# Context products ahead of the first tile's tripling, and two tiles turned a chunk later, in a gather-and-interaction kernel

**Trace summary.** The page is one execution under the profiler, slowest core; times in us unless marked ns, Lnnn a source line. Parts: engine busy times, 40 slices in busy tenths (PEclk is TensorE's granted clock), DMA queues, the critical chain, the costliest instruction groups (busy, mean ns, idle before and its releaser), DMA issues.

```text
span 439.9 us, 9453 instructions
## 1 busy us (share of the span) xinstructions
PE 414.6 (94%) x4072; PEld 387.6 (88%) x4072; DVE 194.0 (44%) x266; ACT 141.9 (32%) x189; POOL 250.9 (57%) x232
## 2 busy tenths in 40 slices
PE   0967999999997999999999999999999999999987
PEld 0844589799996999999999999999999999999977
DVE  1781376193424642475047704581547334533100
ACT  3333215520641144323243423332332343202221
POOL 5777777787777877787778777777720000000000
PEclk9985599999998699999999999999999999999999
DMA  7950371336125530654154514461245105510000
GB/s 244 379 177 7 95 196 25 63 77 189 21 54 134 160 77 9 170 135 106 16 136 106 163 22 102 116 184 23 55 130 162 17 9 160 139 34 1 1 1 0
DMA packets 36224, 42.85 MB, mean 97 GB/s; under 512 B 23294, under 2 KB 27109, under 8 KB 36054
## 3 DMA queue, kind: packets, MB, share of 16 engines
q1 hardware_dynamic: 28246, 38.95, 31.2%
q0 software_dynamic: 7296, 1.88, 4.6%
q10 hardware_dynamic: 640, 1.42, 0.9%
HBM read 13.62 MB, written 0.00 MB: 31 GB/s over the span
## 4 chain that ended last, share of the span: by engine, by line
PE 87%; POOL 3%; DMA 3%; ACT 2%; issue 1%; SPq 1%; DVE 1%; ACTq 0%
PE h1t_ps L724 44%; PE top_ps L769 16%; PE gram_ps L759 8%; POOL rows_sb L337 3%; PE work_ps L823 3%; PE top_ps L786 3%; PE work_ps L842 3%; PE gram_ps L737 2%; PE h1t_ps L872 2%; PE top_ps L778 1%; PE top_ps L779 1%; SPq L254 1%; DMA rows_sb<-tbl,ids_sb 1%; DMA source_sb<-x_sb 1%; PE work_ps L747 1%
## 5 line engine op out<-in xcount | busy, mean ns | idle before, releaser
L337 POOL DMA_INDIRECT rows_sb<-tbl,ids_sb x228 | 250.7, 1100 | 71.8 <-issue 69.2
L724 PE MATMUL h1t_ps<-w_sb,prods 117*128 117x128 f32 x1736 | 215.4, 280 | 3.3 <-DVE prods L577 3.2
L724 PEld LDWEIGHTS h1t_ps<-w_sb,prods 117*128 117x128 f32 x1736 | 203.6, 194 | 9.2 <-DVE prods L577 3.6
L577 DVE TENSOR_TENSOR prods<-source_sb,x_sb 117x512 f32<-117x512 f32 x64 | 59.2, 956 | 69.8 <-PE h1t_ps L724 40.0
L769 PE MATMUL top_ps<-gram,w_sb 128*128 128x128 f32 x624 | 71.1, 275 | 1.4 <-ACT gram L370 1.4
L769 PEld LDWEIGHTS top_ps<-gram,w_sb 128*128 128x128 f32 x624 | 70.3, 192 | 1.5 <-ACT gram L370 1.5
L370 ACT ACTIVATE gram<-gram_ps 128x1280 f32<-128x1280 f32 x32 | 39.6, 1237 | 60.0 <-PE gram_ps L759 60.0
L577 DVE TENSOR_TENSOR prods<-source_sb 117x1024 f32<-117x1024 f32 x64 | 58.2, 952 | 0.0
L359 ACT ACTIVATE h1t_sb<-h1t_ps 128x512 f32<-128x512 f32 x31 | 18.5, 597 | 93.5 <-PE h1t_ps L724 93.5
L759 PE MATMUL gram_ps<-spread,h1t_sb 32*128 32x80 f32 x1024 | 37.1, 283 | 1.4 <-ACT h1t_sb L359 1.4
L759 PEld LDWEIGHTS gram_ps<-spread,h1t_sb 32*128 32x128 f32 x1024 | 32.3, 190 | 5.5 <-ACT h1t_sb L359 1.8
(11 more groups left out here) (76 smaller groups left out, 258.5 us busy)
## 6 DMA issues: line engine op xcount, KB each, us to landing
source_sb<-x_sb SPq DMA_DIRECT2D x154, 156.0 KB
rows_sb<-tbl,ids_sb POOLq DMA_INDIRECT x228, 4.4
hot_near<-hot_ids SPq DMA_DIRECT2D x6, 512.0 KB, 5.4
w_sb<-w SPq DMA_DIRECT2D x1, 2496.0 KB, 18.3
apart_sb<-thrice_sb SPq DMA_DIRECT2D x112, 19.5 KB
source_sb<-x_sb SPq DMA_DIRECT2D x22, 78.0 KB
prods<-hot_ids SPq DMA_DIRECT2D x2, 640.0 KB, 7.8
prods<-hot_ids SPq DMA_DIRECT2D x2, 512.0 KB, 9.3
```

Of the source, the lines that this page charges most:

```text
L337: pool.indirect_dma_start(rows_sb[t % 2][:, f, :], None, tables[f], bass.IndirectOffsetOnAxis(ap=ids_sb[:, t, f:f + 1], axis=0))\
L577: dve.tensor_tensor(to[0:ROWS, k:k + many, :], part[0:ROWS, low:low + many, :], one.to_broadcast([ROWS, many, CHUNK]), ALU.mult).then_inc( ...
L724: last = pe.matmul(h1t_ps[n % 2][:, g, :], at, w0_sb[0:rows_of(k), k, :], start=(k == 0), stop=(k == NP - 1))
```

**Old kernel.**

| what | before |
|---|---|
| timed, median of 3 | 441.25 us |
| profiled execution, its own time | 441.69 us |
| its span in the profile | 439.9 us |
| TensorE busy | 414.6 us (94%) |
| GpSimd busy | 250.9 us (57%) |
| ScalarE busy | 141.9 us (32%) |
| VectorE busy | 194.0 us (44%) |
| granted TensorE clock, 28 to 30 us, 30 to 32, 32 to 54 | 1.00, 0.61, 0.50 |
| granted clock, 54 to 56 us, 56 to 136 | 0.92, 1.00 |
| granted clock, 136 to 140 us, 140 to 148, 148 to 152, 152 to 156 | 0.96, 0.50, 0.76, 1.00 |
| TensorE busy in 28 to 30 us, in 136 to 140 us | 0.00 of 2.00, 1.18 of 4.00 us |
| gathers of the first 45 us, from issue to landing | 2.2 us at least, 5.6 median, 7.3 at most |

**Reference program.**

```python
# 1024 samples, 39 fields, tables of 1,000 to 125,000 rows x 16
e = stack([tbl_f[ids[:, f]] for f in range(39)], axis=1)              # (1024, 39, 16)
h1 = einsum('bfd,bqd,hfq->bhd', e, e,  W0.reshape(128, 39, 39))
h2 = einsum('bfd,bqd,hfq->bhd', e, h1, W1.reshape(128, 39, 128))
z  = sum(concatenate([h1, h2], axis=1), axis=2)                        # (1024, 256)
h  = relu(concatenate([z, dense_ctx], axis=1) @ W_top1 + b_top1)       # dense_ctx: (1024, 16)
h  = relu(h @ W_top2 + b_top2)
y  = h @ W_top3                                                        # (1024, 1)
```

**Modification.** The context products and their copies are interleaved with the first look-ups, on TensorE and on ScalarE, so that all four are done before the first tile is tripled; the bias has a load of its own, issued behind the first table. All four lots of the first tile are copied by ScalarE. Tile 2's tripling moves behind the chunk's last copies in chunk n = 5, and its four turns go to chunk n = 6; tile 3 is tripled in two parts like tile 2, at the end of n = 9, and turned in n = 10 (it was tripled in n = 8 and turned in n = 9). SyncE sends the sources of a tile's first half ahead of its first rows for the sums. The turn of the first x for `spread` goes behind the second step of the first layer instead of the fifth.

```diff
-SPLIT_TILES = 3
+SPLIT_TILES = 4
...
         def lot_slot(t, c, slot):
-            if t == 1:
-                return {(1, 2): 0, (1, 3): 1, (2, 1): 2, (2, 2): 3}.get((c, slot))
-            return slot if 1 < t < TILES - 1 and c == 1 else None
+            if HOT_EARLY <= t + 1 < SPLIT_TILES:
+                return slot if c == 2 else None
+            return slot if SPLIT_TILES <= t + 1 < TILES and c == 1 else None
...
             for t in range(TILES):                       # SyncE
                 if HOT_EARLY < t + 1 < TILES:
                     load_hot_ids(t + 1)
-                if t >= 1:
-                    bring_apart(t, 0)
                 if t < HOT_EARLY:
                     bring_seconds(t)
                 else:
                     bring_sources(t, 0)
                 if t >= 1:
+                    bring_apart(t, 0)
                     bring_apart(t, 1)
                 bring_sources(t, 1)
...
-            for to, of in ((ctx_sb, ctx_t), (wt1c_sb, w_top1c), (bt1_sb[:, :], b_top1)):
+            for to, of in ((ctx_sb, ctx_t), (wt1c_sb, w_top1c)):
                 act.dma_start(to, of).then_inc(ctx_loaded, 16)
             act.dma_start(hot_tab8_sb[:, :, :], hot_tab8).then_inc(hot_tab8_loaded, 16)
+            act.dma_start(bt1_sb[:, :], b_top1).then_inc(bias_loaded, 16)
             act.dma_start(hot_tab10_sb[:, :, :], hot_tab10).then_inc(hot_tab10_loaded, 16)
...
-            for t in range(HOT_EARLY):
-                measure_first(t)
-            act.wait_ge(ctx_loaded, 16 * 3)
+            measure_eight(0)
+            act.wait_ge(bias_loaded, 16)
             copy_given(0)
+            measure_ten(0)
+            copy_given(1)
+            measure_eight(1)
+            measure_ten(1)
+            copy_given(2)
+            copy_given(3)
             triple_part(0, False)
-            for m in range(1, M1 // 128):
-                copy_given(m)
             triple_part(0, True)
-            for lot in range(0, LOTS, 2):
+            for lot in range(LOTS):
                 copy_lot(0, lot, first_turned_ps[lot])
...
-                if t == 1 and c == 1:
-                    triple_part(t + 1, False)
-                    triple_part(t + 1, True)
...
                 if c == 1 and t >= 1:
                     relu_m1(t - 1)
+                if c == 1 and HOT_EARLY <= t + 1 < SPLIT_TILES:
+                    triple_part(t + 1, False)
+                    triple_part(t + 1, True)
...
-            for lot in range(1, LOTS, 2):                # VectorE
-                dve.wait_ge(turned, lot + 1)
-                dve.tensor_copy(x_sb[0]..., first_turned_ps[lot]...).then_inc(turned_copied, 1)
...
-                    if k == 4:                           # TensorE, first_layer1
+                    if k == 1:
                         pe.wait_ge(selected_copied, SOURCES)
                         turn_x(0)
...
+            pe.wait_ge(ctx_loaded, 16 * 2)
+            given(0)
+            given(1)
             first_eight(0)
             first_ten(0)
-            pe.wait_ge(ctx_loaded, 16 * 3)
-            given(0)
+            given(2)
+            given(3)
             first_eight(1)
             first_ten(1)
-            for m in range(1, M1 // 128):
-                given(m)
             pe.wait_ge(ident_loaded, 16)
             pe.wait_ge(given_copied, 2 * (M1 // 128))
-            pe.wait_ge(hot_picked, len(groups_first) * (HOT_EARLY - 1) + 2)
+            pe.wait_ge(hot_picked, len(groups_first) + 2)
...
                 if lots[0] is not None:
-                    pe.wait_ge(hot_picked, hot_count(t + 1))
+                    if lots[0] == 0:
+                        pe.wait_ge(hot_picked, hot_count(t + 1))
+                    else:
+                        pe.wait_ge(turned_copied, LOTS * (t + 1) + lots[0])
                     turn_lot(t + 1, lots[0], work_ps)
```

More of the change, by code:

```diff
@@ L175, in build @@
         ctx_loaded = sem("ctx_loaded")
+        bias_loaded = sem("bias_loaded")
         gathered = [sem(f"gathered{p}") for p in range(2)]
@@ L464, in measure_near, with measure_eight, measure_ten @@
                 measure(hot_near, 0, STEADY, 0)
-            def measure_first(t):
+            def measure_eight(t):
                 act.wait_ge(hot_ids_loaded[t], 16)
                 measure(first_near[t], 0, HOT, 0)
+            def measure_ten(t):
                 act.wait_ge(first_ten_loaded[t], 16)
@@ L683, in _ @@
             dve.tensor_tensor(w0_sb[:, :, :], w0ab_sb, w0ba_sb, ALU.add).then_inc(w0_ready, 1)
-            for lot in range(1, LOTS, 2):
-                dve.wait_ge(turned, lot + 1)
-                dve.tensor_copy(x_sb[0][:, :].rearrange("p (b d) -> p b d", d=D)[:, :, LOT * lot:LOT * (lot + 1)],
-                                first_turned_ps[lot][0:ROWS, :].rearrange("p (d b) -> p b d", d=LOT))\
-                   .then_inc(turned_copied, 1)
             multiply(0, range(STEPS))
```

**Outcome.** New time over old: 1.0378, so slower.

The changed kernel takes 457.42 us (median of 4 runs, 457.09 to 458.24), against 441.18 us before: a ratio of 1.0378, 95% interval 1.035 to 1.0407, so 3.8% slower. The profiled executions took 457.72 and 441.69 us, with spans of 455.9 and 439.9 us. TensorE executes the same 4072 matmuls in both.

A forecast was written before the change was run, and what follows sets the result against it. TensorE was taken to bound the kernel, losing time only where it waits or runs at half clock. Terms -6 + 5 + 4 + 12 = +15 us, less 3, on 441 us gave 453 us, range 442 to 463.

The forecast's parts named there:

- start -6: At the start, context products done earlier free the first turns at about 33 us, saving 6 us; the half clock stays.
- tile 1 +5: In tile 1, the sums' rows issued behind the sources delay the mask, the picks and a look-up: 5 us lost.
- tile 2 +4: At tile 2's handover, x is ready about 3.7 us later against the same work: 4 us lost.
- tile 3 +12: At tile 3's equally late handover, about 2 plus 5 us of waits and 4 to 5 us of half clock: 12 lost.
- allowance of 3: Over the whole sum, 3 us taken off for stalls that overlap or don't halve the clock.
- the term for the clock: Behind tile 3's waits, a clock of 0.50 for some 9 us, as after tile 2's wait before, costing 4 to 5 us.
- the strongest way to be faster: Clock up early at the start saves 5 us more; only tile 3 loses, 7 us without the clock: 437 us; faster 0.12.

**Why the prediction was right.**

The forecast was 453 us, 442 to 463, and slower; the kernel takes 457.42 us. It was a sum of four terms (start -6, tile 1 +5, tile 2 +4, tile 3 +12) less an allowance of 3, and each can be held against TensorE's marks, the starts of each tile's layer 2. That the sum came out only 4 us short owes something to luck: the start gained 4.2 us more than forecast, and the rest cost 8.2 us more.

**Main cause: tile 3 turned a chunk later.** The step: its sources get the same short lead as tile 2's, for 7 us of waits and 4 to 5 us of half clock, 12 in all. Shown, and somewhat larger: the stretch of TensorE from the layer 2 of tile 1 to that of tile 2 grew from 46.58 to 60.98 us, 14.4 us, of which 6.7 us were TensorE's two waits (2.1 for the tripling, 4.6 for the first products) and 7.7 us more busy time for the same matmuls, at a granted clock of 0.86 instead of 1.00. With tile 3 alone put back the kernel takes 443.03 us and the stretch 46.59; with tile 3's late turning alone in the kernel before it takes 454.16 us and the stretch 59.20. So the waits were sized right, and the term for the clock, 4 to 5 us, was too small: the 2.1 us wait for the tripling lowered it too (0.50 from 178 to 182 us), and only the drop behind the longer wait had been counted. With the rows for the sums put back ahead of the sources no drop followed that first wait, and the stretch took 57.59 us, 3.4 us less.

The mechanism is a chain of nearly fixed length against the work that is left. From the first source's issue to the resumed matmuls it takes 12.2 to 12.6 us (12.6 before at tile 2; 12.2 and 12.4 after at tiles 2 and 3), while TensorE in the changed kernel has 7.8 us of work left at that issue (from 189.23 to 196.99 us at tile 3). The difference, 12.4 - 7.8 = 4.6 us, is the wait. The issue instructions alone do not show this: those of the eleven sources end at 198.2 us, but the products that need the first nine start at 200.31. The Trainium skill (Perfetto Trace Analysis, DMA Instruction — HWDGE) says the data's movement is outside the interval that an issue instruction shows; the trace agrees, since VectorE still waits 4.69 us between the first source's product and that one.

**The start: right in kind, the term was too small.** The step: turns at about 33 us and 6 us gained, with the half clock of that stretch staying. Measured: turns at 31.93 us, since the last gather landed after only 2.2 us, and 10.2 us gained at tile 1's first look-up. 7.3 us of that are there when the turns start (39.27 before); the other 2.8 are clock. The step that failed is that TensorE would still idle ahead of the turns and keep the half clock: it was busy without a gap from 12 to 30 us, with 0.03 us idle in the next two, and its granted clock was 0.57 in 26 to 30 us, 1.00 in 30 to 36, 0.57 in 36 to 44 and 1.00 from there, where the kernel before had 0.50 from 32 to 54. So the first half of the strongest way to be faster, a clock that comes up early, came true in part. How much is not fixed by the start alone: in three variants with the same start the clock of 44 to 48 us was 0.50, and the gain at that look-up 8.9 to 9.1 us. Done alone, the start's part gives 436.27 us, 0.9896 of the time before (0.9859 to 0.9932).

**Tile 1: right.** The step: the rows for the sums, now issued behind the sources, hold up the mask, the pick behind it and then the look-up, 5 us. Measured 5.8: VectorE waited 4.14 us, TensorE 3.89, and the rest is the lower clock behind that. With the rows alone sent ahead of the sources again the kernel takes 450.84 us, 6.6 us less, and from the first look-up of tile 1's first chunk to the layer 2 of tile 0 behind it takes 4.91 us again instead of 10.69.

**Tile 2: right.** The step: 4 us from a handover 3.7 us later. Measured 4.4 us between the layer 2 of tile 0 and that of tile 1: 3.4 us more idle (waits of 2.12 and 4.45 us against one of 3.21) and 1.0 us of lower clock. TensorE had 7.8 us of work left at the first source's issue instead of 9.4, which with the wait of 2.1 us for the tripling makes the forecast 3.7. No run changes tile 2 alone, so this is read from the two traces.

**The allowance was wrong.** 3 us had been taken off for stalls that overlap or don't halve the clock. The five waits of 2 us and more at the three tiles came one after the other, the clock was lower behind each of them, and the last layer 2 took 10.60 instead of 8.97 us at a clock of 0.67 in 438 to 442 us. The measured sum is -10.2 + 5.8 + 4.4 + 14.4 + 1.6 = 16.0 us, the difference of the spans.

**What to carry to other kernels.**

Where a transfer chain feeds the bottleneck engine, write down two lengths from the trace: from the first issue to the consumer's resumption, and the work that the engine has left at that moment. Once the second is the shorter, a change that moves the issue later by one stage costs the difference (here 12.4 - 7.8 = 4.6 us), and moving other rows behind it on the same issuing engine is paid where an in-order engine holds them ahead of something urgent. Count each wait of TensorE at its length plus the stretch at half clock that may follow it: here 6.7 us of waits came with 7.7 us of lower clock.

**What the runs showed of the hardware that was not expected.**

The same wait does not always lower the clock. A wait of 2.13 us for the tripling of tile 3 was followed by 0.50 in the changed kernel (178 to 182 us), and one of 2.12 us by 1.00 throughout in the kernel with the rows put back ahead of the sources (172 to 180 us). And in all six kernels (the two of the change and its four variants) TensorE stands idle for 0.69 and then 1.36 us ahead of the last layer 2: the clock fell to about 0.6 behind it in the three kernels with tile 3 late (that layer took 10.60 us in each), and stayed at 1.00 in the three without (8.97 us in each). The windows of the changed kernel, then of the kernel before:

```profile
438.00:442.00 4.00, 3.44 (x19) 3.44 (x20) 0.00 (x0) 0.81 (x2) 0.00 (x0) 0.67 0.00 0
```

```profile
424.00:428.00 4.00, 3.84 (x34) 3.84 (x35) 0.00 (x0) 0.42 (x2) 0.00 (x0) 1.00 0.00 0
```

Nor does a drop always follow an idle stretch. With the same start, TensorE busy in all of 12 to 30 us in both, the clock of 26 to 30 us was 0.57 in the changed kernel and 1.00 in the one with tile 3 put back:

```profile
26.00:30.00 4.00, 4.00 (x23) 4.00 (x22) 3.80 (x9) 2.89 (x2) 2.87 (x4) 0.57 0.32 88
```

```profile
26.00:30.00 4.00, 4.00 (x31) 3.54 (x30) 3.71 (x9) 3.40 (x3) 3.08 (x4) 1.00 0.31 81
```

The Trainium skill (TensorE: Matmul & The Clock Gate, Part 1: The HAM clock gate) says that the array's default is the throttled state, that activity releases it, and that the moment of a change varies from run to run because it depends on where the matmuls fall against a free-running monitor; the rows agree with the last point in so far as equal waits, and equal work, had unequal effects. That this is the reason is not shown here. Whatever the reason, equal waits differed by up to 3.4 us in this kernel's time (3.4 at tile 3, 1.6 at the last layer 2).
